# Graph attention over lists of neighbours: score and weight operations of two tiles in one, value sums two steps behind

## The edit

Ahead, the scores of each tile were held to its list, reduced to a maximum, shifted, summed, inverted and scaled one tile at a time, in six VectorE operations and one exponential on ScalarE. Now these are made once for two tiles, over as many slots as the wider of the two has; the score tile is cleared once, works in place and has two buffers. The large operations over keys and values stay one tile each. The values of a tile are summed two steps after it starts instead of one, ahead of the scores of the step's own tile; TensorE, ScalarE and all that follows move one step later too, and the gathers' steps are recomputed. The columns of the lists are written in working order with `tile_no` (32 small fills), so that two tiles of a pair are neighbours.

```diff
 
-        free = ring_after[n] + 1
-        step = max(n - 4, min(n - 2, free + (free >= 4 and free % 2 == 0)), LISTED[group_of[n]])
+        free = ring_after[n] + 2
+        step = max(n - 4, min(n - 1, free + (free >= 5 and free % 2 == 1)), LISTED[group_of[n]])
         gather_step.append(max(step, gather_step[-1]) if n else 0)
...
         slots_of = sb("slots_of", [P, T])
+        tile_no = sb("tile_no", [P, T])
         neg_half = sb("neg_half", [P, 2 * UNIT])
...
         ring = sb("ring", [P, RU, 2 * D])
-        score = sb("score", [P, S + 1, H])
-        below = [sb(f"below{b}", [P, S + 1, H]) for b in range(2)]
-        weight = [sb(f"weight{b}", [P, S + 1, H]) for b in range(2)]
-        top = sb("top", [P, H])
-        den = sb("den", [P, H])
+
+        score = [sb(f"score{b}", [P, 2, S + 1, H]) for b in range(2)]
+        top = sb("top", [P, 2, H])
+        den = sb("den", [P, 2, H])
         ctx_sb = [sb(f"ctx{b}", [P, D]) for b in range(2)]
...
 
+        def pair_slots(i):
+
+            return max(cap[2 * i], cap[2 * i + 1]) + 1
+
         def exists(n):
...
             filled(nc.gpsimd.memset(neg_half[:, :], -0.5))
+            for n in range(T):
+                filled(nc.gpsimd.memset(tile_no[:, n:n + 1], float(ORDER[group_of[n]][n - FIRST[group_of[n]]])))
             nc.gpsimd.memset(slots_of[:, :], 0.0).then_inc(consts_made, 1)
             pool.wait_ge(consts_made, 2)
             for j in range(JSTEP[1][0], T):
                 x_bo(j)
 
             def gather(n):
-                s, u, c = sorted_at[n], ring_at[n], cap[n]
+                u, c = ring_at[n], cap[n]
                 pool.wait_ge(rec_made, group_of[n] + 1)
                 wait(pool, ctx_ready, max(ring_after[n], n - GB) + 1)
                 wait(pool, x_kept, max(ring_after[n], n - GB) + 1)
                 pool.indirect_dma_start(ring[:, u:u + 2, :].rearrange("p u n -> p (u n)"), None, rec_dram,
-                                        bass.IndirectOffsetOnAxis(rec[:, s, S:S + 1], 0),
+                                        bass.IndirectOffsetOnAxis(rec[:, n, S:S + 1], 0),
                                         bounds_check=N - 1, oob_is_err=False).then_inc(rows_in[n % GB], 16)
                 for i in range(c):
                     pool.indirect_dma_start(ring[:, u + 2 + i, :], None, kv_rows,
-                                            bass.IndirectOffsetOnAxis(rec[:, s, i:i + 1], 0),
+                                            bass.IndirectOffsetOnAxis(rec[:, n, i:i + 1], 0),
                                             bounds_check=2 * N - 1, oob_is_err=False).then_inc(rows_in[n % GB], 16)
...
 
-            def weigh(n):
-                act.wait_ge(below_ready, n + 1)
-                wait(act, ctx_ready, n - 1)
-                nc.scalar.activation(weight[n % 2][:, 0:cap[n] + 1, :], below[n % 2][:, 0:cap[n] + 1, :], ACT.Exp,
-                                     scale=SCALE).then_inc(weights_ready, 1)
+            def weigh(i):
+
+                act.wait_ge(below_ready, i + 1)
+                pair = score[i % 2][:, :, 0:pair_slots(i), :]
+                nc.scalar.activation(pair, pair, ACT.Exp, scale=SCALE).then_inc(weights_ready, 1)
 
...
             for n in range(STEPS):
-                if exists(n - 1):
-                    weigh(n - 1)
-                if exists(n - 2):
-                    copy_att(n - 2)
+                if exists(n - 2) and n % 2 == 0:
+                    weigh((n - 2) // 2)
+                if exists(n - 3):
+                    copy_att(n - 3)
                 if n < FF_STEP:
                     for i in halves_cast(n):
                         cast(i)
+                if exists(n - 4):
+                    square_h(n - 4)
                 if exists(n):
                     keep_x(n)
-                if exists(n - 3):
-                    square_h(n - 3)
-                w = half_of(n, 6, NW)
+                w = half_of(n, 7, NW)
                 if w is not None and w < NU:
                     norm(0, w)
                 if n >= FF_STEP:
                     for i in halves_cast(n)[0:2]:
                         cast(i)
-                if (u := half_of(n, 7, NU)) is not None:
+                if (u := half_of(n, 8, NU)) is not None:
                     for f in range(KF):
                         relu(u, f)
-                if (u := half_of(n, 8, NU)) is not None:
+                if (u := half_of(n, 9, NU)) is not None:
                     keep_y(u, 0)
                     square_y(u, 0)
                 if w is not None and w < NU:
                     copy_h1(w)
                 if w is not None and w >= 3:
                     norm(1, w)
-                if (u := half_of(n, 8, NU)) is not None:
+                if (u := half_of(n, 9, NU)) is not None:
                     keep_y(u, 1)
...
                 link(nc.vector.tensor_copy(place_of[:, :, 0:z], rank_p[:, :, 0:z]))
-                link(nc.vector.tensor_tensor(in_tile[:, 0:z, 0:z], slot_no[:, 0:z].unsqueeze(1).to_broadcast([P, z, z]),
+                link(nc.vector.tensor_tensor(in_tile[:, 0:z, 0:z], tile_no[:, FIRST[g]:FIRST[g] + z].unsqueeze(1).to_broadcast([P, z, z]),
                                              place_of[:, 1, 0:z].unsqueeze(2).to_broadcast([P, z, z]), ALU.is_equal))
...
 
-                s, u, c = sorted_at[n], ring_at[n], cap[n]
+                u, c = ring_at[n], cap[n]
                 keys = ring[:, u + 1:u + c + 2, 0:D]
                 dve.wait_ge(rows_in[n % GB], gathers[n])
                 link(nc.vector.tensor_tensor(keys, keys, ring[:, u, 0:D].unsqueeze(1).to_broadcast([P, c + 1, D]), ALU.mult))
-                link(nc.vector.tensor_reduce(score[:, 0:c + 1, :], keys.rearrange("p c (h d) -> p c h d", h=H), AX.X, ALU.add))
-                dve.wait_ge(held_ready, group_of[n] + 1)
-                link(nc.vector.tensor_tensor(score[:, 1:c + 1, :], score[:, 1:c + 1, :],
-                                             held_to[:, s, 0:c].unsqueeze(2).to_broadcast([P, c, H]), ALU.min))
-                link(nc.vector.tensor_reduce(top[:, :], score[:, 0:c + 1, :].rearrange("p c h -> p h c"), AX.X, ALU.max))
-                wait(dve, weights_ready, n - 1)
-                nc.vector.tensor_tensor(below[n % 2][:, 0:c + 1, :], score[:, 0:c + 1, :],
-                                        top[:, :].unsqueeze(1).to_broadcast([P, c + 1, H]), ALU.subtract)\
-                  .then_inc(below_ready, 1)
+                return mark(nc.vector.tensor_reduce(score[n // 2 % 2][:, n % 2, 0:c + 1, :],
+                                                    keys.rearrange("p c (h d) -> p c h d", h=H), AX.X, ALU.add))
+
+            def hold_scores(i, scored):
+
+                c = pair_slots(i)
+                pair = score[i % 2][:, :, 0:c, :]
+                slots = score[i % 2][:, :, 1:c, :]
+                after(scored)
+                dve.wait_ge(held_ready, group_of[2 * i] + 1)
+                link(nc.vector.tensor_tensor(slots, slots, held_to[:, 2 * i:2 * i + 2, 0:c - 1].unsqueeze(3)
+                                             .to_broadcast([P, 2, c - 1, H]), ALU.min))
+                link(nc.vector.tensor_reduce(top[:, :, :], pair.rearrange("p t c h -> p t h c"), AX.X, ALU.max))
+                nc.vector.tensor_tensor(pair, pair, top[:, :, :].unsqueeze(2).to_broadcast([P, 2, c, H]), ALU.subtract)\
+                    .then_inc(below_ready, 1)
+
+            def share_weights(i):
+
+                w = score[i % 2][:, :, 0:pair_slots(i), :]
+                dve.wait_ge(weights_ready, i + 1)
+                link(nc.vector.tensor_reduce(den[:, :, :], w.rearrange("p t c h -> p t h c"), AX.X, ALU.add))
+                link(nc.vector.reciprocal(den[:, :, :], den[:, :, :]))
+                link(nc.vector.tensor_tensor(w, w, den[:, :, :].unsqueeze(2).to_broadcast([P, 2, pair_slots(i), H]), ALU.mult))
 
             def sum_values(n):
                 u, c = ring_at[n], cap[n]
-                w = weight[n % 2][:, 0:c + 1, :]
+                w = score[n // 2 % 2][:, n % 2, 0:c + 1, :]
                 values = ring[:, u + 1:u + c + 2, D:2 * D]
                 by_head = values.rearrange("p c (h d) -> p c h d", h=H)
-                dve.wait_ge(weights_ready, n + 1)
-                link(nc.vector.tensor_reduce(den[:, :], w.rearrange("p c h -> p h c"), AX.X, ALU.add))
-                link(nc.vector.reciprocal(den[:, :], den[:, :]))
-                link(nc.vector.tensor_tensor(w, w, den[:, :].unsqueeze(1).to_broadcast([P, c + 1, H]), ALU.mult))
                 link(nc.vector.tensor_tensor(by_head, by_head, w.unsqueeze(3).to_broadcast([P, c + 1, H, DK]), ALU.mult))
...
 
+            for b in range(2):
+                scored = mark(nc.vector.memset(score[b][:, :, :, :], 0.0))
+            after(scored)
             for n in range(STEPS):
                 if n == FLAG_STEP + 2:
                     raise_flag()
-                if (w := half_of(n, 5, NW)) is not None:
```

(69 more changed lines are left out.)

## The program it belongs to

```python
mask = adj.astype(jnp.float32) + jnp.eye(n, dtype=jnp.float32)      # n = 4096, about 5 ones a row
q = (h @ Wq.T + bq).reshape(n, 8, 32)                               # k and v alike
scores = jnp.einsum('nhd,mhd->hnm', q, k) / jnp.sqrt(jnp.float32(32))
scores = jnp.where(mask[None, :, :] == 0, jnp.float32(-1000000000.0), scores)
attn = jax.nn.softmax(scores, axis=-1)
ctx = jnp.einsum('hnm,mhd->nhd', attn, v).reshape(n, 256)
attn_out = ctx @ Wo.T + bo
h1 = _layer_norm(h + attn_out, ln1_g, ln1_b)
ff = jax.nn.relu(h1 @ W1.T + b1) @ W2.T + b2                        # 256 -> 1024 -> 256
return _layer_norm(h1 + ff, ln2_g, ln2_b)
```

## The kernel as it stood

| | |
|---|---|
| median of 3 runs | 686.03 us (685.64 to 687.82) |
| profiled execution | 685.81 us, span 684.1 us |
| busy PE, DVE, ACT, POOL | 493.0, 483.8, 320.7, 357.6 us |
| mean granted TensorE clock | 0.872 |
| chain that ended last | DVE 42%, PE 22%, DMA 15%, issue 8%, POOL 6%, ACT 3% |

### One profiled run, no edit

One profiled execution on the slowest core, in us unless ns is written; L12 is line 12 of the kernel. 1 busy time (PEld: TensorE's weight loads), 2 busy tenths in 40 slices (PEclk: granted clock), 3 DMA queues, 4 the chain that ended last, 5 costly groups with the idle time before them and its releaser, 6 DMA issues.

```text
span 684.1 us, 8198 instructions
## 1 busy us (share of the span) xinstructions
PE 493.0 (72%) x2289; PEld 386.8 (57%) x2289; DVE 483.8 (71%) x1149; ACT 320.7 (47%) x673; POOL 357.6 (52%) x373
## 2 busy tenths in 40 slices
PE   3999799453444356777598686988988477999990
PEld 1556456252333244665487475766777356878880
DVE  7552665646678889978977999899947499971121
ACT  1524233313656435665476342556554253565641
POOL 6321121307741444885277257888888788831113
PEclk9999999867587666998799898999999787999996
DMA  7999999999999866867394133446455334400001
GB/s 239 370 397 405 349 381 407 392 357 349 419 417 417 325 220 264 311 239 279 146 336 123 49 97 102 143 129 181 134 166 152 92 119 130 127 26 16 16 17 46
DMA packets 56319, 151.95 MB, mean 222 GB/s; under 512 B 15132, under 2 KB 30236, under 8 KB 48080
## 3 DMA queue, kind: packets, MB, share of 16 engines
q1 hardware_dynamic: 36368, 96.24, 37.3%
q0 software_dynamic: 19904, 55.16, 25.2%
HBM read 141.32 MB, written 20.97 MB: 237 GB/s over the span
## 4 chain that ended last, share of the span: by engine, by line
DVE 42%; PE 22%; DMA 15%; issue 8%; POOL 6%; ACT 3%; SPq 3%; POOLq 0%; DVEq 0%; ACTq 0%
DMA adj_i_sb<-in_adj 8%; DVE ring L950 6%; DVE score L951 6%; DVE ring L970 6%; PE bank L1242 5%; PE bank L1229 5%; DVE ring L974 5%; POOL ring L548 4%; PE bank L1146 3%; PE bank L1128 3%; DMA y_sb<-in_x 3%; DVE ring L775 2%; PE bank L1130 2%; DMA uT<-in_x 1%; DMA rec_scratch<-uT 1%
## 5 line engine op out<-in xcount | busy, mean ns | idle before, releaser
L548 POOL DMA_INDIRECT ring<-rec_scratch,rec x172 | 219.3, 1275 | 52.4 <-issue 52.1
L602 ACT ACTIVATE adj_b_sb<-adj_i_sb 128x2048 bf16<-128x2048 int32 x64 | 122.0, 1907 | 135.0 <-DMA adj_i_sb<-in_adj 120.6
L1242 PE MATMUL bank<-w_sb,uT 128*128 128x256 f32 x512 | 127.3, 406 | 3.5 <-ACT uT L676 2.8
L1229 PE MATMUL bank<-h1T,w_sb 128*128 128x256 f32 x512 | 123.8, 395 | 8.1 <-ACT uT L676 8.1
L1242 PEld LDWEIGHTS bank<-w_sb,uT 128*128 128x128 f32 x512 | 102.5, 205 | 20.7 <-ACT uT L676 5.0
L1229 PEld LDWEIGHTS bank<-h1T,w_sb 128*128 128x128 f32 x512 | 99.9, 199 | 25.1 <-issue 11.4
L1146 PE MATMUL bank<-adj_b_sb,bit_diag 128*128 128x256 bf16 x512 | 79.0, 318 | 16.1 <-DVE adj_b_sb L791 12.8
L676 ACT ACTIVATE uT<-bank,b_sb 128x256 f32<-128x256 f32 x128 | 58.4, 474 | 57.1 <-PE bank L1229 57.1
L1128 PE MATMUL bank<-early,ring 128*128 128x512 f32 x128 | 64.1, 625 | 21.0 <-DMA early<-in_bv 11.7
L1202 PE MATMUL bank<-ident,ctx 128*128 128x128 f32 x64 | 16.2, 342 | 86.2 <-DVE ctx L978 86.2
L1146 PEld LDWEIGHTS bank<-adj_b_sb,bit_diag 128*128 128x128 bf16 x512 | 58.0, 114 | 33.2 <-issue 11.8
(11 more groups left out here) (135 smaller groups left out, 702.9 us busy)
## 6 DMA issues: line engine op xcount, KB each, us to landing
adj_i_sb<-in_adj SPq DMA_DIRECT2D x64, 1024.0 KB, 8.9
rec_scratch<-y_sb SPq DMA_DIRECT2D x12, 512.0 KB, 8.2
rec_scratch<-uT SPq DMA_DIRECT2D x10, 512.0 KB, 8.4
rec_scratch<-ring SPq DMA_DIRECT2D x10, 512.0 KB, 8.6
ring<-in_xT SPq DMA_DIRECT2D x32, 128.0 KB, 8.2
ring<-rec_scratch,rec POOLq DMA_INDIRECT x204, 4.5
y_sb<-in_x SPq DMA_DIRECT2D x12, 128.0 KB, 8.7
uT<-in_x SPq DMA_DIRECT2D x10, 128.0 KB, 8.5
```

The source lines that it names most:

```text
L548: pool.indirect_dma_start(ring[:, u + 2 + i, :], None, kv_rows, bass.IndirectOffsetOnAxis(rec[:, s, i:i + 1], 0), bounds_check=2 * N - 1, ...
L602: nc.scalar.activation(adj_b_sb[:, i % BB, :], adj_i_sb[:, i % AB, :], ACT.Square, accum_out=row_sum[:, t, half:half + 1]).then_inc(adj_ca ...
L1229: ins = nc.tensor.matmul(ff1_ps_at(u, f), w1_sb[:, k, f * P:(f + 1) * P], h1T[:, k, :], start=k == 0, stop=k == KD - 1)
L1242: nc.tensor.matmul(ff2_bank(u, i)[:, 0:D], uT[:, f, i * P:(i + 1) * P], w2_sb[:, f, :], start=f == 0, stop=False)
```

## On the chip

The edit cost 2.6% of the run time.

| | before | after |
|---|---|---|
| median | 686.85 us | 705.98 us (700.76 to 708.98, 4 runs) |
| ratio | | 1.026 (95%: 1.0196 to 1.0324) |
| span of the profiled run | 684.1 us | 703.0 us |
| busy DVE, POOL | 483.8, 357.6 us | 474.3, 365.1 us |

VectorE worked 9.5 us less and the kernel took 19 us more. The page of the changed kernel: busy tenths of 40 slices of 17.6 us, and the engines' shares of the chain that ended last.

The account below looks back on a forecast made before the run. VectorE and GpSimd were taken to share the bound between the group lists and the last context row. Of 18 us fixed VectorE cost saved, 4 of 9 and 2 of 9 us would show, about 6 us: 680 us, range 672 to 689.

Parts of the forecast that it names:

- The sum: Whole kernel: 4 of 9 us saved before about 400 us and 2 of 9 us after; about 6 us less.
- the end on TensorE: Behind 600 us: TensorE works off its feed-forward backlog; the change shifts that order one step and leaves those 84 us alone.
- GpSimd's waits for a variance between 370 and 600 us: Second half: little GpSimd slack, 16.9 us waiting for the variance, 15.2 of it in one wait, limits the gain.
- The strongest way to the other side: Each second step: longer-held ring, VectorE waiting for ScalarE or gathers, 0.7 us at 16 pairs; 692 us; slower 0.17.
- 4 of 9 us: Half before about 400 us: VectorE leads and brings the third lists earlier, so 4 of 9 us saved show.
- The fixed cost saved: Six small VectorE operations: 2.67 us for two tiles against 1.75 a pair, plus fewer gaps; 18 us over 16 pairs.
- From 400 us on GpSimd is full: From about 400 us: gathers run back to back, faster VectorE mostly waits longer; 2 of 9 us saved show.
- The 32 added fills: Start of the kernel: the added fills lie in an idle stretch of GpSimd.

## Looking back

### Why the prediction was wrong

The change was forecast to save 6 us (680 us, 672 to 689); it cost 19 us (705.98 against 686.85 us).

**The step that failed: outside VectorE, the new order of its work was put at nothing.** The sum had saved VectorE time only, and it left the end on TensorE alone. It read GpSimd's waits for a variance between 370 and 600 us alone (16.9 us) and took them for slack. In the whole kernel they were 74.9 us, and the change made them 99.9 us. With the order and the lag of the change but single tiles the kernel took 705.8 us, against 706.0 with pairs: the whole loss comes from the order and the lag with its gather steps, and the pairs neither gained nor lost anything that can be measured.

**The main cause, missed altogether: the variance came to stand behind the freeing of the places.** GpSimd's program has the inverse root of a layer norm, which waits for VectorE's variance, ahead of gathers whose places in the ring buffer are already free. Before, the variance followed the context (the sum over values) that frees the places by 0.34 us. With the value sums moved to the middle of the step it followed by 12.5 us at tile 7, and the gathers there started at 250.95 instead of 231.71 us. Making the variance right behind the sums, and nothing else, took the changed kernel from 706.0 to 697.2 us, and the version without pairs from 705.8 to 696.1 us. Making it late in the old kernel, and nothing else, took that from 686.5 to 703.6 us. So this is about half of the 19 us. Letting the gathers go first is no way out: VectorE then waited 41.2 us for the roots and the kernel took 712.0 us. The Trainium skill, "PSUM — Partial Sum Buffer", section "Engine vs sequencer instructions", says that GpSimd's queue is strictly first in, first out. The trace agrees: GpSimd stood 36.96 us at one root with tile 7's gathers behind it, though their places had been free for 12 us.

**The other half: the lag of two steps and the rest of its order.** With single tiles and an early variance, that is with these alone, the kernel took 696.1 us against 685.9. The strongest way to the other side named a ring held one step longer and weights needed at once, with 692 us; it had the direction, but only 6 of the 19 us. In its trace the kernel with single tiles and an early variance was 1.1 us ahead of the kernel before at the context of tile 13, and 3.9 us behind at that of tile 14, which frees the places for tile 18's gathers. Between the two, VectorE now takes over the third group's lists, with a wait of 3.87 us for TensorE and 1.0 us of work; before, it did so behind the context of tile 14. The difference in the gather queue is 3.3 us by the last tile. 2.9 us more come between the last gather and the last context, and 2.9 on TensorE behind that. What in the lag makes these was not isolated: the cause of this half stays open, apart from what the traces show.

**VectorE was said to lead in the first half, so that 4 of 9 us show there: they were there for a while, and were lost at one wait.** With pairs the context of tile 13 came 3.4 us sooner than with single tiles in the same order (400.90 against 404.27 us). Ahead of the next context VectorE waited 4.40 us for the exponentials of a pair, and that context came 1.2 us later. This is read from the traces. With the variance early, too, pairs gained nothing in the time (697.2 us, against 696.1 with single tiles).

**The fixed cost saved, 18 us of VectorE: right in kind, too large.** The prediction took 0.3 us for an operation on a pair. The maximum and the sum over slots took 0.38 us, the other four 0.25 to 0.29. The six lines fell by 11.8 us busy, and the short gaps ahead of them and of the product behind them by about 3 us, so 15 us. The pair's wait for its exponentials took 18.0 us of idle time. With the variance early, making the exponentials sooner brought that wait to 3.8 us and left the time within noise (695.6 against 697.2 us), as other waits of VectorE grew (13.3 us for cast blocks of the adjacency, against 4.5 us).

**From 400 us on GpSimd is full, and a faster VectorE gains little: right in the main.** From the first gather of tile 18 to that of tile 31 it took 167.6 us before and 167.0 after, and 165.3 to 170.6 us in the six other kernels. So what delays tile 18's first gather reaches the last gather. Tile 17 was still too early to count from: the early variance brought its first gather 17.0 us forward, but that of tile 18 only 6.3 us, since that one waits for the context of tile 14.

**The end on TensorE, said to be left alone: off by 3 us.** From the last context to the end it took 75.8 us instead of 72.9.

**The 32 added fills were free**, as said: they ended before 29 us, and GpSimd's next work waited for a transfer until 36.95 us.

In sum, by medians of kernels that differ in one part each: the lag and its order +10.2 us (685.9 to 696.1), the variance at the start of its step +9.7 (to 705.8), pairing +0.2 (to 706.0). The 95% intervals of the ratios are 0.4 to 0.6% wide to either side, some 3 to 4 us, so the last of these is nothing and the first two are clear.

### What to carry to other kernels

When work is moved within one engine's order, list for each other in-order queue what it waits for and in which sequence; an operation of 0.16 us that another queue waits for can cost more than all the large ones that are saved. A rule that puts a small dependent operation ahead of transfers because the two become ready together holds only while they do: check it again whenever either producer moves. And where the gather queue is full, ask for each saving whether it makes the first gather of the full stretch start sooner, or the queue's entries fewer: here a lead of 3.4 us ended in one wait ahead of that gather.

### What the runs showed of the hardware

In the trace of the kernel before an indirect gather takes GpSimd 1.0 us, except beside some of VectorE's long operations with two inputs in SBUF, the on-chip memory. VectorE and GpSimd in the kernel before, at a tile of 16 slots:

```profile
546.90 4.68 DVE L950 TENSOR_TENSOR ring<-ring 128x4352 f32<-128x4352 f32 x1
551.62 4.69 DVE L951 TENSOR_REDUCE score<-ring 128x136 f32<-128x4352 f32 x1
```

```profile
547.28 5.18 POOL L548 DMA_INDIRECT ring<-rec_scratch,rec  x1 [0.31 <-issue]
552.76 1.00 POOL L548 DMA_INDIRECT ring<-rec_scratch,rec  x1 [0.30 <-issue]
```

The gather beside the product took 5.18 us, the one beside the reduction of the same size 1.00 us. Of all 236 gathers and scatters of that trace, 96 ran at a time with a VectorE operation with two inputs of 0.45 us or more. They took 1.66 us in the mean, and 58 of them over 1.1 us. The other 140 took 1.01 us in the mean, and none over 1.25 us. As an estimate that is about 62 us of GpSimd time (96 times 0.65) in a kernel whose second half that queue paces; no run changed one of the two to show it. The Trainium skill, "GPSIMD Engine Reference", section "Key points", says that GpSimd shares its memory interfaces with VectorE and contends with VectorE instructions that have two SBUF inputs; the trace agrees with these numbers.
